# Spreads and dense rounds in halves of 64 output partitions, and another order of SyncE's loads and stores, in a compressed-interaction tower

## What was changed

Each spread's matmul becomes two, of output partitions 0 to 63 and 64 up. The first two dense rounds are split in the same way, and their input tiles `z23` and `zin_b` shrink to one tile's columns, with the dense features kept in `dense` and copied in by ScalarE. Layer 1's rows are ordered (j, f) in place of (f, j), so its third chunk has 72 rows in place of 120 in the spread, the product, the contraction and the load of `turned`. SyncE's program interleaves the next tile's store of `common` and loads of `turned` with the loads of `units` of the second half.

```diff
-            for h in range(2):
-                spread_units(0, 0, h)
+            store_x1(0, 0)
+            load_units(0, 0, range(UNIT_GROUPS))
+            store_x1(0, 1)
+            load_units(0, 1, range(UNIT_GROUPS))
+            store_x0(1, 0)
+            load_turned(1, 0, range(L1_CHUNKS))
             for t in range(1, TILES):
-                for h in range(2):
-                    turn_fields(t, h)
-                for h in range(2):
-                    spread_units(t, t % 2, h)
+                store_x0(t, 1)
+                load_turned(t, 1, range(L1_CHUNKS))
+                store_x1(t, 0)
+                load_units(t, 0, range(UNIT_GROUPS))
+                store_x1(t, 1)
+                if t < TILES - 1:
+                    load_units(t, 1, (0,))
+                    store_x0(t + 1, 0)
+                    load_units(t, 1, (1,))
+                    load_turned(t + 1, 0, (0, 1))
+                    load_units(t, 1, (2,))
+                    load_turned(t + 1, 0, (2,))
+                    load_units(t, 1, (3,))
+                else:
+                    load_units(t, 1, range(UNIT_GROUPS))
...
-                rows = P if layer == "L2" else COMMON_ROWS
+                rows = P if layer == "L2" else L1_ROWS[c]
...
                     act.wait_ge(z1_done, 2 * i)
+                    act.wait_ge(mlp_in, 16 * 7)
+                    copy(zin_b[H:H + D, :], dense[H:H + D, bass.ds(at, P)])
...
                 for half in range(2):
-                    last = pe.matmul(spread[ring][0:rows, half * BLK:(half + 1) * BLK], sel[:, first:first + rows],
-                                     src[:, cols(h, half)], start=True, stop=True)
+                    for lo, hi in ((0, H), (H, rows)):
+                        last = pe.matmul(spread[ring][lo:hi, half * BLK:(half + 1) * BLK], sel[:, first + lo:first + hi],
+                                         src[:, cols(h, half)], start=True, stop=True)
...
                         for m in range(N1 // P):
-                            pe.matmul(dst[:, m * P:(m + 1) * P], wt1b_sb[:, m * P:(m + 1) * P], zin_b[:, bass.ds(at, P)],
-                                      start=True, stop=False)
-                            last = pe.matmul(dst[:, m * P:(m + 1) * P], wt1a_sb[:, m * P:(m + 1) * P],
-                                             z23[:, bass.ds(at, P)], start=False, stop=True)
+                            for e in range(2):
+                                pe.matmul(dst[e * H:(e + 1) * H, m * P:(m + 1) * P], wt1b_sb[:, unit_half(m, e)],
+                                          zin_b[:, :], start=True, stop=False)
+                            for e in range(2):
+                                last = pe.matmul(dst[e * H:(e + 1) * H, m * P:(m + 1) * P], wt1a_sb[:, unit_half(m, e)],
+                                                 z23[:, :], start=False, stop=True)
...
                             for k in range(N1 // P):
-                                last = pe.matmul(dst[:, m * P:(m + 1) * P], wt2_sb[:, k, m * P:(m + 1) * P], h1[:, k, :],
-                                                 start=(k == 0), stop=(k == N1 // P - 1))
+                                for e in range(2):
+                                    last = pe.matmul(dst[e * H:(e + 1) * H, m * P:(m + 1) * P],
+                                                     wt2_sb[:, k, unit_half(m, e)], h1[:, k, :],
+                                                     start=(k == 0), stop=(k == N1 // P - 1))
```

More of the change, by code:

```diff
@@ L54 @@
 X0_ROWS = F + L1_CHUNKS * J_CHUNK - 1
+L1_ROWS = [F * min(J_CHUNK, JS - J_CHUNK * c) for c in range(L1_CHUNKS)]
 FIELD_GROUPS, FIELDS = 3, 8
@@ L170, in build_tower @@
         gram = sb("gram", [P, NC, P])
-        z23 = sb("z23", [P, B])
+        z23 = sb("z23", [P, P])
         z1 = sb("z1", [P, 2 * TILES, BLK // D])
-        zin_b = sb("zin_b", [H + D, B])
+        dense = sb("dense", [H + D, B])
+        zin_b = sb("zin_b", [H + D, P])
         h1 = sb("h1", [P, N1 // P, P])
@@ L298, in _, with store_x1 @@
             for dst, src in ((wt1a_sb[:, :], wt1a), (wt1b_sb[:, :], wt1b), (wt2_sb[:, :, :], wt2), (wt3_sb[:, :], wt3),
-                             (bt1_sb[:, :], bt1), (bt2_sb[:, :], bt2), (zin_b[H:H + D, :], dense_t)):
+                             (bt1_sb[:, :], bt1), (bt2_sb[:, :], bt2), (dense[H:H + D, :], dense_t)):
                 sp.dma_start(dst, src).then_inc(mlp_in, 16)
-            def spread_units(t, slot, h):
+            def store_x1(t, h):
                 sp.wait_ge(x1_done, 2 * t + h + 1)
@@ L307, in spread_units, with load_units @@
                         .then_inc(x1_stored, 16)
+            def load_units(t, h, js):
                 sp.wait_ge(x1_stored, 64 * t + 32 * (h + 1))
-                for j in range(UNIT_GROUPS):
+                for j in js:
                     if t >= 2:
@@ L314, in spread_units, with store_x0 @@
                     rows = x1_dram[h][j * UNITS:(j + 1) * UNITS, :].rearrange("v (u c) -> v u c", u=1)
-                    sp.dma_start(units[slot][:, j, h * HALF:(h + 1) * HALF], rows.to_broadcast([UNITS, FIELDS, HALF]))\
-                        .then_inc(units_in[slot][h][j], 16)
-            def turn_fields(t, h):
+                    sp.dma_start(units[t % 2][:, j, h * HALF:(h + 1) * HALF], rows.to_broadcast([UNITS, FIELDS, HALF]))\
+                        .then_inc(units_in[t % 2][h][j], 16)
+            def store_x0(t, h):
                 sp.wait_ge(common_done, 2 * t + h + 1)
@@ L322, in turn_fields, with load_turned @@
                     sp.dma_start(x0_dram[h][first:first + rows, :],
-                                 common[0:rows * J_CHUNK:J_CHUNK, h * HALF:(h + 1) * HALF]).then_inc(x0_stored, 16)
+                                 common[0:rows, h * HALF:(h + 1) * HALF]).then_inc(x0_stored, 16)
+            def load_turned(t, h, cs):
                 sp.wait_ge(x0_stored, 64 * (t - 1) + 32 * (h + 1))
-                for c in range(L1_CHUNKS):
+                for c in cs:
                     if h == 1:
@@ L330, in turn_fields @@
                         sp.wait_ge(pairs_done, item(t - 2, plan(t - 2).items.index(("L1", c, 0, 1))) + 1)
-                    rows = x0_dram[h][c * J_CHUNK:c * J_CHUNK + F, :].rearrange("f (j x) -> f j x", j=1)
+                    rows = x0_dram[h][c * J_CHUNK:c * J_CHUNK + F, :].rearrange("(j f) x -> j f x", j=1)
                     steps = [list(d) for d in rows.ap]
-                    steps[1] = [HALF, J_CHUNK]
-                    sp.dma_start(turned[c][:, :], bass.AP(rows.tensor, rows.offset, steps)).then_inc(turned_in[c], 16)
-            for h in range(2):
-                spread_units(0, 0, h)
-            for t in range(1, TILES):
-                for h in range(2):
-                    turn_fields(t, h)
-                for h in range(2):
-                    spread_units(t, t % 2, h)
+                    steps[0] = [HALF, L1_ROWS[c] // F]
+                    sp.dma_start(turned[c][0:L1_ROWS[c], :], bass.AP(rows.tensor, rows.offset, steps))\
+                        .then_inc(turned_in[c], 16)
+            store_x1(0, 0)
[4 more added lines that the diff above has]
+            load_turned(1, 0, range(L1_CHUNKS))
+            for t in range(1, TILES):
+                store_x0(t, 1)
[13 more added lines that the diff above has]
+                    load_units(t, 1, range(UNIT_GROUPS))
             sp.wait_ge(misc_free, rounds(TILES - 1) + len(SIDE_LAST) + len(TAIL))
@@ L466, in take @@
                     act.wait_ge(misc_free, number)
-                    copy(z23[0:H, bass.ds(at, P)], gram[0:H, L2_CHUNKS, :])
+                    copy(z23[0:H, :], gram[0:H, L2_CHUNKS, :])
                     act.wait_ge(z1_done, 2 * i)
+                    act.wait_ge(mlp_in, 16 * 7)
+                    copy(zin_b[H:H + D, :], dense[H:H + D, bass.ds(at, P)])
                     for half in range(2):
-                        copy(zin_b[0:H, bass.ds(at, P)].rearrange("p (h e b) -> p e h b", e=2, b=BLK // D)[:, half],
+                        copy(zin_b[0:H, :].rearrange("p (h e b) -> p e h b", e=2, b=BLK // D)[:, half],
                              z1[half * H:(half + 1) * H, bass.ds((i - 1) * 2, 2), :])
                     for b in range(2):
-                        last = copy(z23[H:P, bass.ds(at + b * (P // 2), P // 2)], src[b * H:(b + 1) * H, 0:P // 2])
+                        last = copy(z23[H:P, b * (P // 2):(b + 1) * (P // 2)], src[b * H:(b + 1) * H, 0:P // 2])
                     last.then_inc(misc_free, 1)
@@ L560, in spread_item @@
                 _, c, _, h = what
-                spread_x0(SEL_L1 + c * COMMON_ROWS, COMMON_ROWS, x0_next, h, ring)
+                spread_x0(SEL_L1 + c * COMMON_ROWS, L1_ROWS[c], x0_next, h, ring)
             def contract(number, what, tile, buf):
@@ L582, in contract, with unit_half @@
                 last.then_inc(main_done, 1)
+            def unit_half(m, e):
+                return slice(m * P + e * H, m * P + (e + 1) * H)
```

(13 more changed lines are left out.)

## What the kernel has to compute

```python
e = jnp.stack([tbl_0[ids[:, 0]], ...], axis=1)            # (1024, 24, 16)
X0 = Xk = e
for W in (W0, W1, W2):                                    # 64 outputs each
    Wr = W.reshape(F_, Xk.shape[1], 64)
    Xk = jnp.einsum('bfd,bhd,fho->bod', X0, Xk, Wr)
    outs.append(Xk.sum(axis=2))
z = jnp.concatenate(outs, axis=1)                         # (1024, 192)
h = jnp.concatenate([z, dense_ctx], axis=1)               # (1024, 208)
h = jnp.maximum(h @ W_top1 + b_top1, 0.0)                 # 512
h = jnp.maximum(h @ W_top2 + b_top2, 0.0)                 # 256
y = h @ W_top3
```

## Where the time went without the edit

| what | value |
|---|---|
| median of 3 runs | 441.81 us (441.24 to 443.05) |
| profiled execution, its own time | 443.19 us |
| span of its trace | 441.3 us |
| TensorE busy | 371.8 us (84%) |
| VectorE busy | 303.3 us (69%) |
| ScalarE busy | 133.8 us (30%) |
| GpSimd busy | 196.5 us (45%) |
| 280 to 380 us: TensorE / VectorE busy | 99.35 / 86.03 us of 100 |
| granted TensorE clock, mean | 0.976 |
| TensorE idle, waiting for `pairs` at L580 | 11.4 us, 9 times |
| VectorE waiting for `turned` | 45.6 us, 12 times, longest 7.4 |
| VectorE waiting for a spread | 15.2 us, 9 times |
| VectorE waiting for `units` | 10.6 us, 7 times |

### One profiled run, no edit

One profiled execution on the slowest core, in us unless ns is written; L12 is line 12 of the kernel. 1 busy time (PEld: TensorE's weight loads), 2 busy tenths in 40 slices (PEclk: granted clock), 3 DMA queues, 4 the chain that ended last, 5 costly groups with the idle time before them and its releaser, 6 DMA issues.

```text
span 441.3 us, 6888 instructions
## 1 busy us (share of the span) xinstructions
PE 371.8 (84%) x2604; PEld 156.6 (35%) x2604; DVE 303.3 (69%) x305; ACT 133.8 (30%) x274; POOL 196.5 (45%) x196
## 2 busy tenths in 40 slices
PE   0004966994898998999989999999999999999995
PEld 0002211231244533453345334443453345434564
DVE  1002538888674999299939993999599949999700
ACT  1003010231332343135322523244234423412442
POOL 5777777788777877768750775000000000000000
PEclk9999995998899999999999999999999999999999
DMA  7100178466885598658875787687658666873000
GB/s 208 10 7 6 7 164 196 104 170 176 194 211 155 164 220 192 168 171 184 192 178 177 162 194 169 183 206 179 177 176 202 161 170 193 196 173 73 1 1 2
DMA packets 27205, 64.79 MB, mean 147 GB/s; under 512 B 7247, under 2 KB 10759, under 8 KB 27180
## 3 DMA queue, kind: packets, MB, share of 16 engines
q1 hardware_dynamic: 21036, 62.87, 54.1%
q0 software_dynamic: 6144, 1.59, 4.1%
HBM read 58.06 MB, written 6.38 MB: 146 GB/s over the span
## 4 chain that ended last, share of the span: by engine, by line
PE 48%; DMA 26%; issue 7%; DVE 7%; POOL 5%; ACT 4%; SPq 3%; DVEq 0%; ACTq 0%
PE acc L580 29%; DMA turned<-x_dram 10%; DMA x_dram<-common 8%; PE spread L554 5%; POOL emb L357 5%; DVE pairs L385 5%; DMA units<-x_dram 4%; PE misc L625 2%; DMA x_dram<-x 2%; PE misc L597 2%; PE misc L618 1%; PE misc L634 1%; PE misc L609 1%; SPq L322 1%; PE misc L620 1%
## 5 line engine op out<-in xcount | busy, mean ns | idle before, releaser
L385 DVE TENSOR_TENSOR pairs<-spread,units 128x1024 f32<-128x1024 f32 x192 | 223.5, 1214 | 21.2 <-DMA units<-x_dram 10.6
L357 POOL DMA_INDIRECT emb<-in_tbl,ids_sb x192 | 196.3, 1022 | 76.4 <-issue 57.6
L580 PE MATMUL acc<-pairs,w_sb 128*64 128x512 f32 x768 | 196.0, 614 | 5.9 <-DVE pairs L385 5.6
L385 DVE TENSOR_TENSOR pairs<-turned,common 120x1024 f32<-120x1024 f32 x42 | 51.1, 1217 | 45.6 <-DMA turned<-x_dram 45.6
L580 PEld LDWEIGHTS acc<-pairs,w_sb 128*64 128x64 f32 x768 | 45.6, 137 | 84.1 <-issue 58.3
L580 PE MATMUL acc<-pairs,w 120*64 120x512 f32 x180 | 52.5, 669 | 11.7 <-DVE z L390 5.8
L554 PE MATMUL spread<-x0parts,sel 72*128 72x512 bf16 (+1 forms) x140 | 46.3, 419 | 5.6 <-DVE pairs L385 3.6
L597 PE MATMUL misc<-ident_b,parts 128*72 128x128 bf16 x120 | 10.6, 238 | 40.2 <-DVE parts L287 37.3
L445 ACT ACTIVATE x<-acc 128x512 f32<-128x512 f32 x31 | 18.6, 600 | 69.9 <-PE acc L580 69.9
L458 ACT ACTIVATE x0diag<-misc,mask 128x384 f32<-128x384 f32 x64 | 31.7, 611 | 18.4 <-PE misc L600 18.4
L445 ACT ACTIVATE x0parts<-misc 72x1024 bf16<-72x1024 bf16 x15 | 15.2, 1015 | 48.8 <-PE misc L597 48.7
(11 more groups left out here) (56 smaller groups left out, 194.8 us busy)
## 6 DMA issues: line engine op xcount, KB each, us to landing
units<-x_dram SPq DMA_DIRECT2D x64, 512.0 KB, 6.4
turned<-x_dram SPq DMA_DIRECT2D x42, 480.0 KB
x_dram<-x SPq DMA_DIRECT2D x32, 128.0 KB
emb<-in_tbl,ids_sb POOLq DMA_INDIRECT x192
x_dram<-common SPq DMA_DIRECT2D x14, 96.0 KB
x_dram<-common SPq DMA_DIRECT2D x14, 56.0 KB
w_sb<-in_w SPq DMA_DIRECT2D x2, 384.0 KB
wt_sb<-in_wt SPq DMA_DIRECT2D x1, 512.0 KB, 6.0
```

Source lines behind the costliest of these rows:

```text
L357: pool.indirect_dma_start(out=e3[:, f, :], out_offset=None, in_=tables[f], in_offset=bass.IndirectOffsetOnAxis(ap=ids_sb[:, t, f:f + 1], a ...
L385: dve.tensor_tensor(pairs[buf][0:rows, :], source[0:rows, :], other[0:rows, h * HALF:(h + 1) * HALF], ALU.mult).then_inc(pairs_done, 1)
L580: last = pe.matmul(acc[half * H:(half + 1) * H, :], w, pairs[buf][0:rows, half * BLK:(half + 1) * BLK], start=first, stop=final)
```

## A guess before measuring

TensorE was taken to bound the late steps. Savings of 13.6 us (spreads), 3.6 (dense rounds), about 1.5 (prologue and tail) and 4 (waits for turned), less under 1 for the copy, gave about 22 us: 420 us, range 409 to 432.

## Timing with the edit

The edit cost 12.4% of the run time.

The changed kernel takes 496.81 us (median of 10 runs, 491.98 to 501.62) against 441.67 us before: a ratio of 1.1239, 95% interval 1.1192 to 1.1286. It is 12% slower. Ratios leave out executions in a slower state, here the one of 501.62 us, and in the first experiment the one of 435.84.

The account below looks back on a forecast made before the run.

Parts of the forecast that it names:

- The step that failed: Loads of turned: the third chunk's 72 rows shorten one load in three but no product; no separate gain given.
- The rival named as the strongest: SyncE holds units loads 1 to 3; VectorE stalls some 3 us in six steps, split spreads give nothing: 455 us; slower 0.06.
- the 4 us counted for it: VectorE's waits for turned, 45.6 us: store of common behind one units load, not four; TensorE hides most, 4 us counted.
- The TensorE term: Split spreads and dense rounds: 13.6 us for 62 spreads, 3.6 for 12 dense rounds, about 1.5 in prologue and tail.
- 0.22 us off each spread: Spreads in the steps: from about 0.65 to 0.43 us with halves side by side, 62 times, 13.6 us.
- 0.3 us off each dense round: Dense rounds taking 1.98 us: an estimated 0.3 us less in each of 12, 3.6 us.
- The sum, some 17 us in the steps: Steps' savings on TensorE: 13.6 us from 62 spreads and 3.6 us from 12 dense rounds.
- The statement that the late steps are bounded by TensorE: Late steps, 280 to 380 us: TensorE busy 99%, VectorE 86%, one step 44.53 us, so TensorE bounds them.

Follow-up runs that it names:

- the first experiment: The changed kernel with only layer 1's rows put back to (f, j), split halves and SyncE's new order kept: 430.77 us, ratio 0.9727 against the kernel before.

## Review

### Why the prediction was wrong

The forecast was 420 us, in a range of 409 to 432, with a chance of 0.89 for faster. The kernel took 496.81 us.

**The main cause.** The change reorders layer 1's rows, and with that it moves the 5 or 3 shifts `j` to the outermost dimension of the load of `turned` (layer 1's operand, stored to DRAM and loaded back shifted), where the 24 fields had been. By the DMA share each load then uses about five or three of the 16 DMA engines: the share while they run was 0.33 and 0.20, at 126 and 82 GB/s, against 0.77 and 253 GB/s before, with a store among the old loads. SyncE issues all loads and stores in one order, and the store of x1 (layer 1's result) behind these loads held it 12.4 us in place of 2.9; counted from the issue of the loads of `turned`, those of `units` (layer 2's operand, which read that store) started after 15.7 us in place of 9.6, and VectorE waited for both operands, 58.7 and 38.3 us in place of 45.6 and 10.6. Two runs show that this is the cause: with these rows and loads alone in the old kernel it took 502.73 us (before: 442.37), and with each load of the changed kernel issued as 24-row loads, one for each `j`, it took 426.39 us.

**The step that failed** is the sentence "The 72 rows shorten one load in three but no product." It priced the load by its bytes and entered no more than a small gain; measured, the new loads cost some 70 us (496.81 with them, 426.39 with the same bytes in loads of 24 rows). The half about the product was right (1222 ns for 72 rows, 1223 for 120). But the load's access pattern had been rewritten in the same lines of the diff, and its time was taken over from the old shape. Fewer bytes, by 13% for each half, went at a half to a third of the rate. Nothing in the trace of before could price the new shape exactly. But there the DMA share was 0.71 from 120 to 400 us and VectorE already waited 45.6 us for these loads, which spoke against hiding a much slower transfer; that is an argument of hindsight, and no run tests it.

**The rival named as the strongest** was SyncE holding loads of `units` behind the next tile's `common`, for 455 us. It is not what made the loss: with the old rows put back and the new order kept, the kernel took 430.77 us, and without the new order 435.89. The order gains, close to the 4 us counted for it. The symptom named, late `units`, did appear (38.3 us of waits in place of 10.6), but mainly from slow loads ahead in the queue: with the new rows and loads alone, in the old order, it was 35.0. The order itself gives and takes. With the whole change but loads of 24 rows, the first half's store of `common` is through after 2.4 us in place of 8.9, as the forecast had it, and the second half's after 7.3 in place of 6.5; the waits for `units` are 14.9 us, against 12.3 with the split halves alone.

**The TensorE term was nearly right in its durations and too large as a gain.** The forecast took 0.22 us off each spread and 0.3 us off each dense round; with the split halves alone the trace shows 0.21 and 0.23. The forecast put all of it down to the two halves of a spread running side by side; in the trace the spread itself gives 0.11 us (0.54 to 0.43), and the item ahead of it another 0.10 (1.01 to 0.91). The sum, some 17 us in the steps, was entered in full. The kernel with the halves alone took 435.89 us, only 6.5 less than before: busy time fell by 14.1 us, and TensorE's waits for VectorE's products grew from 15.0 to 22.7, with VectorE waiting for `turned` in turn. The statement that the late steps are bounded by TensorE held for its 99% busy share, not for what stood close behind it. In the chain of work that ended last, DMA already had 26% of the span before, against TensorE's 48%; with the halves alone it was 31% each. With the new order and 24-row loads as well, TensorE had 59% and DMA 16%.

**What the forecast was worth without the load.** The kernel with everything of the change except the loads' shape took 426.39 us, inside the range and 6 us above the forecast. So two mistakes must be kept apart: one omitted term of some 70 us, and a TensorE term entered in full. That the rest came so near to 420 is in part luck: in the order in which the parts were put together, the halves gave 6.5 us where some 17 and more were counted, the order 5 to 7, and the new rows, in loads of 24 rows, another 2 to 4 that the forecast had not listed by itself.

**Part of the loss is the clock.** In the changed kernel TensorE stood six times for 3.95 to 5.94 us before a spread, and each of these spreads then took 1.05 or 1.06 us in place of some 0.6: a stretch at the lower of the clock's two levels. This is TensorE's timeline on both sides of one such wait:

```profile
333.22 1.89 PE L611 MATMUL acc<-pairs,w_sb 128*64 128x512 f32 x8
...
341.93 1.06 PE L585 MATMUL spread<-x0parts,sel 72*64 72x512 bf16 x4 [3.95 <-DVE pairs L413]
342.78 3.62 PE L611 MATMUL acc<-pairs,w_sb 128*64 128x512 f32 x8
```

and the window over the second part:

```profile
341.90:346.30 4.40, 4.37 (x12) 1.11 (x12) 4.40 (x5) 1.02 (x1) 0.00 (x0) 0.50 0.70 161
```

After 3.95 us without work the granted clock is 0.50 (1.2 in place of 2.4 GHz), and two items take 3.62 us in place of 1.89. From 120 to 400 us the mean granted clock is 0.92, and 1.00 before. That is why TensorE's busy time rose to 375.8 us although its spreads and dense rounds are shorter at full clock. It came with the waits: with the 24-row loads, and the same number of matmuls, the clock is 0.99 in the same stretch and TensorE is busy for 353.1 us. How much of the 55 us the lower clock makes was not separated.

### What to carry to other kernels

When a diff reorders rows, read every transfer's access pattern again from its outermost dimension, before counting its bytes; the DMA share in a window in which it runs alone, times 16, tells about how many engines it keeps busy. On a queue that also carries store-and-reload round trips, a narrow transfer costs what stands behind it, not only its own reader. And a saving on the busiest engine counts in full only up to the slack of the next one: look in the chain of work that ended last for what will take its place.

### What was not expected of the hardware

A load of 480 KB with 5 rows outermost moved at 126 GB/s and one of 288 KB with 3 at 82, while the same bytes as 96 KB loads of 24 rows, in a stretch with stores mixed in, went at 183 GB/s, and the old loads, with a store among them, at 253. Issuing thirteen small loads in place of three cost SyncE 2.9 us more a half (5.19 in place of 2.27) and yet the kernel took 14% less time. A spread in two halves of 64 output partitions takes 0.43 us between contractions that go in halves, against 0.54 us at 128, and the item ahead of it shrinks as well, from 1.01 to 0.91 us in the kernel with the halves alone. The Trainium skill ("TensorEngine Tiling (Array Packing)", section "Key Properties") says that a change of the tiling mode drains the engine; the 0.21 us that item and spread lose together when no such change stands between them agree with it, though no run here took the drain alone.
